# Unread products in TensorE's queue, ahead of four kinds of step of a decoder kernel

## The chip, the cores and the metric

The kernel runs on one core of one Trainium2 chip. The metric is the device time of one execution in microseconds. Before the change the median of three runs is 313.0 us (311.0 to 313.9).

## The reference

One decoder layer over x of 4 batches x 512 rows x 128 columns and a context of 4 x 77 x 128, in three parts, each followed by a residual and a normalisation:

```python
x = layernorm(x + attn(x))            # 16 heads of 8, q and k normalised, causal softmax, W_out
x = layernorm(x + xattn(x, ctx))      # 8 heads of 64 over 77 context rows, Wq, Wk, Wv, Wo, bo
x = layernorm(x + ffn(x))             # activations and weights rounded to 8 bits, silu(gate) * up, down
```

In the cross attention the kernel multiplies out the weights and the context first. A[b] = Wq Wk' ctx' gives the scores of all 8 heads as one product with x (128 x 616), and VO[b] = ctx Wv Wo (616 rows, with bo as one more) gives the output as one product with the probabilities.

## The kernel before

A batch has T = 4 tiles of 128 rows. Self attention is cut into 16 units of 4 heads (4 units to a batch) and 96 score steps. Every engine walks through one list of steps, ORDER, that is written by hand as numbers on a common time axis and sorted once. Each engine issues its own part of each step, so the order within an engine's queue is fixed, and engines meet through semaphores alone.

On TensorE the score products of batch b + 1 (`scores`, L1142, into the two halves of `ring`), the products of probabilities and values (`heads_a` and `heads_b`, L1153, into `avb`) and the turning of their results (`o_turn`, L1098) stand interleaved with what remains of batch b. That remainder is, in order:

- `o_full`: four 128 x 128 turns of the attention output `o_nat`, which VectorE wrote (L823); ScalarE copies the result to `o_full` (L581).
- `w_out`: the output projection (L1253). VectorE adds the residual and takes statistics, POOL the inverse root, VectorE normalises X (L697).
- `x1T`: four turns of the normalised X; ScalarE copies them to `x1T`, a part of the tile `late` (L588).
- for each of the batch's four tiles: `cross`, two score products with A (L1267); VectorE subtracts the maxima, ScalarE takes the exponential, VectorE the sums, and POOL divides (L467, tile `s`); `pT`, the turns of the probabilities in two steps (L1098 and L1276), copied by ScalarE into `p2T`, also a part of `late` (L600, L605); `cross_out`, five accumulating products with VO (L1285); VectorE adds the residual.

For the last batch nothing of a next batch is left to stand between, and its four tiles use memory of their own. Batch 2's remainder also shares its stretch with `fwT`, the turning of the rounded weights of the last part (L1202), which VectorE prepares in `wk_sb`.

All small products of TensorE write into three banks that go round in ORDER's order (`take`). Before a step writes, `take` waits until the reader of the bank's last holder is done. A wait in TensorE's queue holds up everything behind it.

`X` is the residual stream, `identb` a bf16 identity of 128 x 128 that the kernel holds from the start.

Of the kernel before, what the change touches and what calls it, by code (L numbers as in the profile page):

```python
# [12 lines left out]
P = 128  # L13
# [13 lines left out]
def decoder_kernel(nc, x, ctx_in, w_qkv, q_scale, k_scale, w_out, wq, wk, wv, wo, bo,  # L27
                   clip_x, clip_down, w_gate, w_up, w_down, out):
    B, S, D = x.shape
    M = ctx_in.shape[1]  # L30
    T = S // P
# [24 lines left out]
    with es:  # L56
# [7 lines left out]
        X = sb("X", [P, NT, D])  # L64
        ident = sb("ident", [P, P])
        identb = sb("identb", [P, P], BF16)
# [17 lines left out]
        o_nat = sb("o_nat", [P, T, D])  # L84
# [991 lines left out]
        def _(pe):  # L1076
# [19 lines left out]
            def turn(to, views):  # L1096
                for t, view in enumerate(views):
                    last = pe.transpose(to[:, t * P:(t + 1) * P], view, ident[:, :])  # L1098
                return last

            def pair_turn(work, b, j):
                for a in range(2):
                    for t in range(T):
                        last = pe.transpose(work.bitcast(BF16)[:, a * S + t * P:a * S + (t + 1) * P],
                                            stack_pairs[:, a, t, j, :], identb[:, :])
                return last
# [103 lines left out]
            for kind, n in ORDER:  # L1210
# [32 lines left out]
                elif kind == "guard":  # L1243
                    row_maxima(n)
                elif kind == "o_full":
                    pe.wait_ge(o_normed, G * (n + 1))
                    turn(take("o_full", n), [o_nat[:, t, :] for t in range(T)]).then_inc(of_psum, 1)
                elif kind == "w_out":
                    pe.wait_ge(of_ready, n + 1)
                    pe.wait_ge(wo_in, 16)  # L1250
# [3 lines left out]
                                         start=True, stop=True)  # L1254
                    last.then_inc(wout_psum, 1)
                elif kind == "x1T":
                    pe.wait_ge(x1_ready, n + 1)
                    turn(take("x1T", n), [X[:, n * T + t, :] for t in range(T)]).then_inc(x1T_psum, 1)
                elif kind == "prep":
                    prep(n)  # L1260
                elif kind == "fwT":
                    weight_turn(n)
                elif kind == "cross":
                    tile, a = divmod(n, 2)
                    b, t = divmod(tile, T)
                    pe.wait_ge(x1T_ready, b + 1)
                    pe.matmul(take("cross", n)[:, 0:CM // 2], x1T[:, t * P:(t + 1) * P],  # L1267
                              A[:, b, a * (CM // 2):(a + 1) * (CM // 2)], start=True, stop=True).then_inc(s2_psum, 1)
                elif kind == "pT":
                    tile, last_chunk = divmod(n, 2)  # L1270
                    pe.wait_ge(p2_ready, tile + 1)
                    work = take("pT", n)
                    if not last_chunk:
                        turn(work, [s2_of(tile)[:, c * P:(c + 1) * P] for c in range(CHUNKS - 1)]).then_inc(p2T_psum, 1)
                    else:
                        pe.transpose(work[0:LAST, 0:P], s2_of(tile)[:, (CHUNKS - 1) * P:CM],  # L1276
                                     ident[:, :]).then_inc(p2T_psum, 1)
                elif kind == "cross_out":
                    b = n // T
                    pe.wait_ge(p2T_ready, 2 * (n + 1))  # L1280
                    pe.wait_ge(vo_in[b], 16 * 3)
                    work = take("cross_out", n)
                    for c in range(CHUNKS):
                        r = P if c < CHUNKS - 1 else LAST + 1
                        last = pe.matmul(work[:, 0:D], p2T_of(n)[0:r, c, :], VO[0:r, b, c, :], start=(c == 0),  # L1285
                                         stop=(c == CHUNKS - 1))
                    last.then_inc(x2_psum, 1)
# [73 lines left out]
```

## Time and profile before

| | us |
|---|---|
| median of 3 runs | 313.0 (311.0 to 313.9) |
| the profiled execution | 310.82 |
| its span, first to last instruction | 309.1 |
| TensorE busy with products (PE) | 212.4, 69% |
| TensorE busy with weight loads (PEld) | 119.8, 39% |
| VectorE busy (DVE) | 191.4, 62% |
| ScalarE busy (ACT) | 167.4, 54% |
| GpSimd busy (POOL) | 103.2, 33% |
| mean granted clock of TensorE | 0.843 of full |

No engine is busy for the whole span. The chain that ended last passes through TensorE for 34% of the span and through VectorE for 21%. A row of the timeline gives a step's start, its length from the first start to the last end, the engine, the line and the operation, what is written and read with the shapes, the number of records merged into the row, and in brackets how long the engine had been idle before it and what ended that.
### The profile page before, as it was taken

The page shows a single profiled execution, that of the slowest core. Times are in us where ns is not written, and L with a number is a line of the kernel's source. Part 1 is how long each engine was busy: PE and PEld are TensorE (multiplying, and loading weights), DVE is VectorE, ACT ScalarE, POOL GpSimd, SP SyncE. Part 2 cuts the span into 40 slices and gives each one's busy share as a digit, 9 for nine tenths or more (in the row PEclk, how much of TensorE's full clock was granted, in tenths as well). Part 3 has the DMA queues.
Part 4 walks back from the last instruction along what each step waited for, and adds up shares of the span by engine and source line. Part 5 has one row for each costly group of instructions (what it writes and reads, how often), then busy time and mean ns, then how long its engine had stood idle before and what let it go on. Part 6 is the DMA issues. An engine that isn't in the chain of part 4 may idle for free.

```text
span 309.1 us, 4627 instructions
## 1 busy us (share of the span) xinstructions
PE 212.4 (69%) x1529; PEld 119.8 (39%) x1529; DVE 191.4 (62%) x566; ACT 167.4 (54%) x268; POOL 103.2 (33%) x160
## 2 busy tenths in 40 slices
PE   0677987694969996968986859987538651742410
PEld 0345762132334654433544434455325541311310
DVE  0488669425955566866655686654535837596972
ACT  1174666587666768457767345874101410975343
POOL 6030135233540535414363224344210423340231
PEclk9999997598698999589999778999955995785555
DMA  4700134993292000097000000000000000000022
GB/s 134 209 0 3 41 86 122 124 197 108 48 171 56 2 1 2 1 173 102 0 2 2 1 0 2 0 2 0 0 4 0 0 0 0 0 2 0 1 68 68
DMA packets 37460, 13.38 MB, mean 43 GB/s; under 512 B 25859, under 2 KB 37051, under 8 KB 37435
## 3 DMA queue, kind: packets, MB, share of 16 engines
q1 hardware_dynamic: 36680, 12.51, 19.4%
q10 hardware_dynamic: 755, 0.55, 0.6%
q8 instruction: 14, 0.23, 0.3%
q14 instruction: 11, 0.09, 0.1%
HBM read 4.45 MB, written 2.31 MB: 22 GB/s over the span
## 4 chain that ended last, share of the span: by engine, by line
PE 34%; DVE 21%; ACT 8%; issue 8%; POOL 4%; POOLq 0%; DVEq 0%; ACTq 0%
PE avb L1153 6%; PE banks L1285 6%; PE banks L1098 6%; PE banks L1267 4%; PE ring L1142 4%; DVE X L697 3%; ACT PT L520 3%; DVE stat L691 3%; PE banks L1253 2%; DVE hmaxs L1019 2%; PE ring L1267 1%; DVE QK L1027 1%; POOL rstd L462 1%; POOL rstd L498 1%; DVE mv L685 1%
## 5 line engine op out<-in xcount | busy, mean ns | idle before, releaser
L520 ACT ACTIVATE PT<-ring 128x1024 f32<-128x1024 f32 x64 | 64.9, 1022 | 42.8 <-PE ring L1142 42.8
L436 POOL TENSOR_SCALAR_AFFINE_SELECT PT<-PT 128x256 f32<-128x256 f32 (+1 forms) x96 | 46.6, 518 | 35.3 <-ACT PT L523 35.3
L1153 PE MATMUL avb<-PT,v_aug 128*32 128x128 f32 (+3 forms) x512 | 48.0, 498 | 1.8 <-POOL PT L436 1.8
L1142 PE MATMUL ring<-QK 51*128 51x384 bf16 (+3 forms) x256 | 36.5, 327 | 5.8 <-ACT PT L520 5.0
L467 POOL TENSOR_TENSOR s<-s,srec 128x616 f32<-128x616 f32 x12 | 14.6, 1217 | 42.7 <-DVE srec L971 42.7
L1142 PEld LDWEIGHTS ring<-QK 51*128 51x128 bf16 x256 | 10.7, 95 | 37.2 <-ACT PT L520 17.4
L1153 PEld LDWEIGHTS avb<-PT,v_aug 128*32 128x32 f32 x512 | 14.4, 118 | 22.4 <-issue 17.3
L1285 PE MATMUL banks<-VO,late 128*128 128x128 f32 (+1 forms) x120 | 18.6, 308 | 4.1 <-ACT late L605 4.1
L523 ACT ACTIVATE PT<-ring 128x512 f32<-128x512 f32 x32 | 19.1, 598 | 0.3 <-PE ring L1142 0.3
L1285 PEld LDWEIGHTS banks<-VO,late 128*128 128x128 f32 (+1 forms) x120 | 16.5, 214 | 6.4 <-ACT late L605 6.0
L1267 PE MATMUL banks<-A,late 128*128 128x308 f32 x52 | 18.6, 472 | 0.0
L895 DVE TENSOR_REDUCE smax<-banks 128x4 f32<-128x308 f32 x26 | 12.2, 468 | 9.1 <-PE banks L1267 9.0
L969 DVE TENSOR_REDUCE ssum<-s 128x8 f32<-128x616 f32 x12 | 9.5, 792 | 12.2 <-ACT s L591 12.2
L1231 PE MATMUL banks<-w_qkv_sb,xT 128*128 128x384 f32 x32 | 15.1, 575 | 2.5 <-DVE xT L918 2.5
L1098 PE MATMUL banks<-ident,X 128*128 128x128 f32 x32 | 6.5, 338 | 15.1 <-DVE X L697 8.0
L576 ACT ACTIVATE oT_sb<-avb 128x512 f32<-128x512 f32 x16 | 9.6, 598 | 13.4 <-PE avb L1153 13.4
L697 DVE TENSOR_SCALAR X<-X,mv,rstd 128x128 f32<-128x128 f32 x32 | 11.0, 412 | 6.2 <-POOL rstd L462 3.9
L820 DVE RECIPROCAL rden<-banks 128x16 f32<-128x16 f32 x16 | 4.0, 247 | 17.3 <-PE banks L1098 17.3
L679 DVE BATCH_NORM_STATS2 stat<-qkv_nat 128x6 f32<-128x128 f32 x32 | 7.7, 282 | 10.3 <-ACT qkv_nat L536 10.3
L536 ACT ACTIVATE qkv_nat<-banks 128x384 f32<-128x384 f32 x16 | 7.9, 494 | 11.4 <-PE banks L1231 11.4
L462 POOL TENSOR_TENSOR rstd<-mv,neg_half 128x4 f32<-128x4 f32 x4 | 4.0, 1008 | 27.9 <-DVE mv L687 27.9
L1333 PE MATMUL banks<-wdT,NS 128*128 128x128 bf16 (+1 forms) x48 | 5.8, 312 | 10.5 <-DVE NS L1045 10.5
(186 smaller groups left out, 440.2 us busy)
## 6 DMA issues: line engine op xcount, KB each, us to landing
X<-in_x_dram SPq DMA_DIRECT2D x4, 256.0 KB, 7.3
VO<-vo_d SPq DMA_DIRECT2D x4, 256.0 KB
out_dram<-X SPq DMA_DIRECT2D x4, 256.0 KB, 2.3
vo_d<-late SPq DMA_DIRECT2D x2, 308.0 KB
vo_d<-s SPq DMA_DIRECT2D x2, 308.0 KB
QK<-NS SPq DMA_TRANSPOSE x24, 3.4
wk_sb<-in_L_xattn_Wk_dram SPq DMA_DIRECT2D x1, 256.0 KB, 8.0
wv_sb<-in_L_xattn_Wv_dram SPq DMA_DIRECT2D x1, 256.0 KB, 8.6
```

The source lines that it names most:

```text
L436: last = pool.affine_select(out=v, in_=v, pattern=[[0, v.shape[1]], [1, P]], compare_op=ALU.is_ge, fill=0.0, base=0, channel_multiplier=-1)
L467: pool.tensor_tensor(pr, pr, srec[:, :].unsqueeze(2).broadcast_to([P, CH, M]), ALU.mult).then_inc(p2_ready, 1)
L520: nc.scalar.activation(PT[:, s % NPT, 1024 * r:1024 * r + w], ring[:, n % 2, 0:w], ACT.Exp).then_inc(probs_ready, 1)
L523: nc.scalar.activation(PT[:, s % NPT, 2048:2560].rearrange("p (a n) -> p a n", a=2), ring[:, n % 2, :].rearrange("p (a n) -> p a n", a=2)[ ...
L697: last = v.tensor_scalar(view, view, mv[:, j, 0:1], rstd[:, j:j + 1], ALU.subtract, ALU.mult)
L895: after(v.tensor_reduce(smax[:, a, :], sc, AX.X, ALU.max))
L1098: last = pe.transpose(to[:, t * P:(t + 1) * P], view, ident[:, :])
L1142: last = pe.matmul(ring[:, n % 2, 512 * a + col:512 * a + col + S - kt * P], QK[at, b % 2, 1, j, kt * P:(kt + 1) * P], QK[at, b % 2, 0, j, ...
L1153: last = pe.matmul(avb[32 * j:32 * j + 32, kt * P:S], v_aug[:, b % 2, kt, h * VW:h * VW + 32], PT[:, (2 * u + j // 2) % NPT, col:col + S - ...
L1231: pe.matmul(take("qkv", n)[:, 0:3 * D], xT[:, t * P:(t + 1) * P], w_qkv_sb[:, :], start=True, stop=True).then_inc(qkv_psum, 1)
L1267: pe.matmul(take("cross", n)[:, 0:CM // 2], x1T[:, t * P:(t + 1) * P], A[:, b, a * (CM // 2):(a + 1) * (CM // 2)], start=True, stop=True). ...
L1285: last = pe.matmul(work[:, 0:D], p2T_of(n)[0:r, c, :], VO[0:r, b, c, :], start=(c == 0), stop=(c == CHUNKS - 1))
```

## The change

A helper `spin` issues n bf16 products of the identity with itself, repeated to 512 columns, into the bank that the next step has just taken. The step's own first product starts the bank afresh, so nobody reads what they leave; the text calls them fillers below. They stand in TensorE's queue behind the wait for the bank and ahead of the wait for the step's data:

- 5 ahead of `o_full` and 5 ahead of `x1T`, in batches 0, 1 and 2;
- 4 ahead of the first part of `pT`, and 3 ahead of `cross_out`, for the first and the last tile of batches 0, 1 and 2.

In `pT` and `cross_out` the wait for the bank moves ahead of the wait for the data, for all tiles. The instructions of the other engines, and their order, are the same.

```diff
--- before.py
+++ after.py
@@ -1098,6 +1098,12 @@
                     last = pe.transpose(to[:, t * P:(t + 1) * P], view, ident[:, :])
                 return last
 
+            def spin(work, n):
+
+                for _ in range(n):
+                    pe.matmul(work, identb[:, :], identb[:, :].unsqueeze(1).broadcast_to([P, 4, P]), start=True,
+                              stop=True)
+
             def pair_turn(work, b, j):
                 for a in range(2):
                     for t in range(T):
@@ -1243,8 +1249,10 @@
                 elif kind == "guard":
                     row_maxima(n)
                 elif kind == "o_full":
+                    work = take("o_full", n)
+                    spin(work, 5 if n < B - 1 else 0)
                     pe.wait_ge(o_normed, G * (n + 1))
-                    turn(take("o_full", n), [o_nat[:, t, :] for t in range(T)]).then_inc(of_psum, 1)
+                    turn(work, [o_nat[:, t, :] for t in range(T)]).then_inc(of_psum, 1)
                 elif kind == "w_out":
                     pe.wait_ge(of_ready, n + 1)
                     pe.wait_ge(wo_in, 16)
@@ -1254,8 +1262,10 @@
                                          start=True, stop=True)
                     last.then_inc(wout_psum, 1)
                 elif kind == "x1T":
+                    work = take("x1T", n)
+                    spin(work, 5 if n < B - 1 else 0)
                     pe.wait_ge(x1_ready, n + 1)
-                    turn(take("x1T", n), [X[:, n * T + t, :] for t in range(T)]).then_inc(x1T_psum, 1)
+                    turn(work, [X[:, n * T + t, :] for t in range(T)]).then_inc(x1T_psum, 1)
                 elif kind == "prep":
                     prep(n)
                 elif kind == "fwT":
@@ -1268,8 +1278,10 @@
                               A[:, b, a * (CM // 2):(a + 1) * (CM // 2)], start=True, stop=True).then_inc(s2_psum, 1)
                 elif kind == "pT":
                     tile, last_chunk = divmod(n, 2)
+                    work = take("pT", n)
+                    if not last_chunk and tile < LATE:
+                        spin(work, 4 if tile % T in (0, T - 1) else 0)
                     pe.wait_ge(p2_ready, tile + 1)
-                    work = take("pT", n)
                     if not last_chunk:
                         turn(work, [s2_of(tile)[:, c * P:(c + 1) * P] for c in range(CHUNKS - 1)]).then_inc(p2T_psum, 1)
                     else:
@@ -1277,9 +1289,11 @@
                                      ident[:, :]).then_inc(p2T_psum, 1)
                 elif kind == "cross_out":
                     b = n // T
+                    work = take("cross_out", n)
+                    if n < LATE:
+                        spin(work, 3 if n % T in (0, T - 1) else 0)
                     pe.wait_ge(p2T_ready, 2 * (n + 1))
                     pe.wait_ge(vo_in[b], 16 * 3)
-                    work = take("cross_out", n)
                     for c in range(CHUNKS):
                         r = P if c < CHUNKS - 1 else LAST + 1
                         last = pe.matmul(work[:, 0:D], p2T_of(n)[0:r, c, :], VO[0:r, b, c, :], start=(c == 0),
```

Two places in TensorE's queue, with the semaphores that each instruction waits for. The first is the turn of probabilities of batch 0's first tile, `pT` (s: probabilities), behind a unit's last products into avb. Before:

```order
L1153 MATMUL avb<-PT,v_aug 32x128 x4
L1098 MATMUL banks<-ident,s 128x128 [waits s2_ready,p2_ready]
L1098 MATMUL banks<-ident,s 128x128 x3
L1276 MATMUL banks<-ident,s 104x128 [waits s2_ready,p2_ready]
L1098 MATMUL banks<-ident,X 128x128 [waits s2_ready,x_in3]
L1098 MATMUL banks<-ident,X 128x128 x3
L1142 MATMUL ring<-QK 128x256 [waits probs_ready]
```

With the change:

```order
L1159 MATMUL avb<-PT,v_aug 32x128 x4
L1104 MATMUL banks<-identb 128x512 [waits s2_ready]
L1104 MATMUL banks<-identb 128x512 x3
L1098 MATMUL banks<-ident,s 128x128 [waits p2_ready]
L1098 MATMUL banks<-ident,s 128x128 x3
L1288 MATMUL banks<-ident,s 104x128 [waits p2_ready,s2_ready]
L1098 MATMUL banks<-ident,X 128x128 [waits s2_ready,x_in3]
L1098 MATMUL banks<-ident,X 128x128 x3
L1148 MATMUL ring<-QK 128x256 [waits probs_ready]
```

Four fillers (L1104) stand between, with the bank's wait on the first of them and the data's wait still on the turn. Everything behind, the next scores too, stands behind the fillers.

The second is the output product of batch 1's last tile, `cross_out` (VO), behind the scores of 256 columns and the turn of the rounded weights (wk_sb). Before:

```order
L1142 MATMUL ring<-QK 128x256 [waits probs_ready]
L1142 MATMUL ring<-QK 128x256
L1202 MATMUL banks<-identb,wk_sb 128x128 [waits fw_quant]
L1202 MATMUL banks<-identb,wk_sb 128x128
L1202 MATMUL banks<-identb,wk_sb 128x96
L1285 MATMUL banks<-VO,late 128x128 [waits p2T_ready,vo_in1]
L1285 MATMUL banks<-VO,late 128x128 x4
```

With the change:

```order
L1148 MATMUL ring<-QK 128x256 [waits probs_ready]
L1148 MATMUL ring<-QK 128x256
L1208 MATMUL banks<-identb,wk_sb 128x128 [waits fw_quant]
L1208 MATMUL banks<-identb,wk_sb 128x128
L1208 MATMUL banks<-identb,wk_sb 128x96
L1104 MATMUL banks<-identb 128x512 [waits p2T_ready]
L1104 MATMUL banks<-identb 128x512 x2
L1299 MATMUL banks<-VO,late 128x128 [waits vo_in1,p2T_ready]
L1299 MATMUL banks<-VO,late 128x128 x4
```

Three fillers stand behind the weights' turn, and so behind its wait for VectorE.

## Rows read from the trace of the kernel before

**Rows 1.** The page's 40 slices: granted clock of TensorE in tenths.

```profile
PEclk9999997598698999589999778999955995785555
```

**Rows 2.** Sums by stretch: span, busy (count) by engine, PEclk, DMA.

```profile
88.90:92.30 3.40, 1.31 (x26) 0.55 (x18) 2.19 (x7) 1.81 (x3) 3.04 (x6) 1.00 1.23 142
92.30:95.70 3.40, 3.39 (x12) 2.17 (x12) 0.55 (x2) 1.38 (x2) 0.59 (x2) 0.50 0.80 153
97.00:119.00 22.00, 21.79 (x168) 12.62 (x167) 13.33 (x43) 16.23 (x28) 9.22 (x13) 1.00 0.01 1
119.60:123.00 3.40, 1.03 (x9) 0.61 (x7) 2.73 (x8) 3.40 (x7) 2.51 (x4) 1.00 0.00 0
123.00:129.80 6.80, 6.46 (x32) 3.05 (x36) 5.91 (x17) 3.71 (x6) 1.95 (x3) 0.50 0.00 0
136.70:140.00 3.30, 3.30 (x17) 1.34 (x15) 1.86 (x9) 1.95 (x3) 0.00 (x0) 0.50 1.37 176
170.80:174.20 3.40, 3.12 (x15) 2.55 (x15) 0.87 (x4) 0.00 (x0) 0.00 (x0) 0.50 0.01 2
181.00:187.80 6.80, 5.49 (x29) 3.88 (x33) 5.09 (x17) 3.03 (x5) 0.00 (x0) 0.50 0.00 0
```

**Rows 3.** Waits of TensorE, whole span: total us, times, longest.

```profile
PE banks L1098 <- DVE o_nat L823: 5.4, 3, 2.1
...
PE banks L1202 <- DVE wk_sb L871: 4.1, 2, 2.5
...
PE banks L1098 <- POOL s L467: 3.7, 3, 1.6
```

**Rows 4.** Timeline of TensorE, last part: start, us, instruction, count, idle before.

```profile
265.24 1.06 PE L1320 MATMUL ring<-NS,wgT 128*128 128x512 bf16 x2
...
266.10 0.51 PE L1320 MATMUL avb<-NS,wgT 128*96 128x512 bf16 x1
...
272.08 0.38 PE L1320 MATMUL avb<-NS,wgT 128*96 128x512 bf16 x1
...
272.29 0.38 PE L1320 MATMUL banks<-NS,wgT 128*96 128x512 bf16 x1
```

**Rows 5.** Timeline of TensorE, post-attention work of batch 0.

```profile
84.42 0.66 PE L1098 MATMUL banks<-ident,o_nat 128*128 128x128 f32 x4
...
85.76 1.16 PE L1253 MATMUL banks<-w_out_sb,o_full 128*128 128x128 f32 x8 [0.23 <-ACT o_full L581]
...
92.31 1.11 PE L1098 MATMUL banks<-ident,X 128*128 128x128 f32 x4 [2.10 <-DVE X L697]
...
95.92 0.39 PE L1142 MATMUL ring<-QK 51*128 51x384 bf16 x4
...
101.74 0.66 PE L1098 MATMUL banks<-ident,s 128*128 128x128 f32 x4
...
104.48 1.28 PE L1285 MATMUL banks<-VO,late 128*128 128x128 f32 x10
...
123.34 2.51 PE L1285 MATMUL banks<-VO,late 128*128 128x128 f32 x10 [1.66 <-ACT late L605]
```

**Rows 6.** Timeline of TensorE, post-attention work of batch 1.

```profile
136.27 1.76 PE L1253 MATMUL banks<-w_out_sb,o_full 128*128 128x128 f32 x8 [0.25 <-ACT o_full L581]
...
143.09 0.66 PE L1098 MATMUL banks<-ident,X 128*128 128x128 f32 x4 [0.80 <-DVE X L697]
...
145.15 0.39 PE L1142 MATMUL ring<-QK 51*128 51x384 bf16 x4
```

**Rows 7.** Timeline of TensorE, post-attention work of batch 2.

```profile
182.31 1.12 PE L1098 MATMUL banks<-ident,o_nat 128*128 128x128 f32 x4 [1.58 <-DVE o_nat L823]
...
184.12 2.07 PE L1253 MATMUL banks<-w_out_sb,o_full 128*128 128x128 f32 x8
...
191.25 0.66 PE L1098 MATMUL banks<-ident,X 128*128 128x128 f32 x4 [0.56 <-DVE X L697]
...
217.29 1.38 PE L1285 MATMUL banks<-VO,late 128*128 128x128 f32 x10 [0.74 <-ACT late L605]
```

## The prediction

> **What bounds the kernel now.** I began with the page's slices for the granted clock [rows 1]: between a quarter and three quarters of the span it dips again and again below full speed, to between 5 and 8 tenths in a slice. TensorE has two levels, 1.2 and 2.4 GHz, so these are slices in which it spent part of the time at the lower one. The sums by stretch show what came before and what it cost [rows 2]. From 88.9 us TensorE was busy 1.31 of 3.40 us, and the next 3.40 us were granted half the clock with the engine working all the time (3.39). It is the same at 119.6 (1.03 of 3.40 busy, then 6.80 us at half clock), and further stretches at half clock begin at 136.7, 170.8 and 181.0. Between them lies another regime: from 97 to 119 us TensorE is busy 21.79 of 22.00 us at full clock. There TensorE itself is the bound, and anything put into its queue is added to the end.
>
> Then the waits of TensorE, and its timeline around the four kinds of place that the change touches. The waits that a filler could use are for o_nat (three, longest 2.1 us), for the normalised x (2.10, 0.80 and 0.56 us), for the probabilities at a batch's last tiles (three, 3.7 us in all), and for a copy of ScalarE before the output product (1.66 us) [rows 3, 5, 6].
>
> **What a filler costs.** One is a bf16 product of 512 columns on the full array. At full clock such products follow each other 0.21 us apart (272.08 to 272.29, of 128x512 bf16). At half clock two take 0.86 (265.24 to 266.10), 0.43 each [rows 4]. I take half of that, 0.215, for one at full clock. So 3, 4 and 5 fillers are 0.64, 0.86 and 1.08 us, and twice that at half clock. There are 72: 3 times 5 before attention output, 3 times 5 before normalised x, 6 times 4 before probabilities, 6 times 3 before output products. At full clock they add 72 x 0.215 = 15.5 us of TensorE's time. The Trainium skill, "TensorE: Matmul & The Clock Gate", section "Back-to-back issue gap", gives a sustained 131 ns for 512 columns beside 216 ns for an isolated gap. By the 131 the 29 fillers that I find on the path (below) would be 2.4 us cheaper, and the sum 0.6 us in place of 3.0. The row at 272 shows 0.21, so this trace agrees with the larger figure.
>
> **The sum, place by place.** A filler is free where TensorE waits for data anyway, and costs its full time where it does not. A stretch at half clock that is avoided gives back what lies on the path.
> - *Attention output, batch 0* (84.42): no wait stands before it [rows 5]. The scores behind it feed ScalarE, and its own copy and the output projection follow. +1.08.
> - *Normalised x, batch 0* (92.31): a wait of 2.10 hides the five. They fill the idle end of the stretch in which the clock was lost, so I take it that the clock is kept. From this turn to the next scores of 384 columns it is 92.31 to 95.92 = 3.61 us at half clock. The same steps in batch 1 at full clock are 143.09 to 145.15 = 2.06 [rows 5, 6]. -1.55.
> - *First tile of batches 0, 1 and 2*: in batch 0 the turn of probabilities (101.74) and the output product (104.48) stand without a wait [rows 5], in the stretch where TensorE is full; batches 1 and 2 have the same two steps without a wait. 4 + 3 fillers are 1.50, three times: +4.50. Swapping the order of bank and data here is worth nothing, since both were there already.
> - *Last tile of batch 0*: the turn waits for POOL (longest such wait 1.6 [rows 3]) and hides its four; the output product (123.34) waits 1.66 and hides its three. If they keep the clock, the product takes 1.38 in place of 2.51 [rows 5]; 1.38 is what the one at 217.29 took at full clock [rows 7]. What TensorE saves after it disappears in the next wait, that for o_nat, which VectorE ends. -1.13.
> - *Attention output, batch 1*: the 2.1 us wait for o_nat hides the five. If the clock holds, the projection at 136.27 takes 1.16 (as at 85.76) in place of 1.76 [rows 5, 6]: -0.60. The saving behind it widens the wait of 0.80 at 143.09 enough for the five there. 0.
> - *Last tile of batch 1*: the turn's four are hidden. The output product's three come behind the turn of the quantised weights, which itself waits 2.5 us for wk_sb [rows 3], so they start only when that is over. +0.64.
> - *Attention output, batch 2* (182.31): the wait is 1.58, and the clock has fallen at 181.0 [rows 2, 7]. Five at half clock are 2.15, so +0.57. They also bring back the clock earlier, and the projection at 184.12 could take 1.16 in place of 2.07: -0.91. Together -0.34.
> - *Normalised x, batch 2* (191.25): the wait is 0.56 and the five are 1.08. Between 0 (if TensorE arrives earlier) and +0.52 I take the middle, +0.26.
> - *Last tile of batch 2*: waits of up to 1.6 for POOL and 0.74 at 217.29 [rows 3, 7]; the bank of the second is freed by a copy that comes late. Between 0 and +0.64, nearer the first: +0.20.
>
> Batch 3 gets none. No other engine's queue changes and no DMA is added. In sum 1.08 - 1.55 + 4.50 - 1.13 - 0.60 + 0.64 - 0.34 + 0.26 + 0.20 = 3.06, **+3.0 us**. The fillers on the path with their full time are 5 + 7 x 3 + 3 = 29. The trace does not show what a filler adds by standing between products of another shape. It is nothing at least; at most I take one more filler's 0.21 at each of the nine places above, 1.9 us. I take nothing, since neighbours of other shapes follow each other without a listed wait in [rows 5], and keep the 1.9 for the high end.
>
> The profiled execution took 310.82 us, 2.2 below the median of 313.0. Executions of the same program lie between 310.8 and 313.9, so where the clock falls need not be the same in each, and I set the sum on the median: **316.0 us**. On the profiled execution it would be 313.8.
>
> **Rivals.**
> - *The clock is kept and all of it counts* (faster). The five stretches at half clock from 92.3 to 187.8 hold 3.39 + 6.46 + 3.30 + 3.12 + 5.49 = 21.8 us of TensorE's time [rows 2]; at full clock at best half, 10.9 saved. Against it stand the unhidden fillers, 1.08 + 4.50 + 0.64 + 0.52 + 0.20 = 6.9. That is -4.0: 309.0. It decides itself at the waits that follow each stretch: if o_nat and x come earlier too, this case holds. Against it: VectorE ends these waits, and its work does not shorten. Chance 0.10.
> - *The clock falls all the same* (slower). Fillers too short to hold it leave the costs alone, and at half clock where it had fallen: 1.08 + 4.50 + 0.28 (1.08 less 0.80, batch 1) + 1.29 + 0.57 + 0.52 + 0.64 = 8.9, so 321.9. For it: at 181.0 the clock falls before the fillers begin, and stays low although TensorE works 5.49 of 6.80 us. Against it: they more than double the work in the weak stretches. Chance 0.12.
> - *The first tiles absorb their fillers.* If another engine sets the pace there, the 4.50 goes and -1.4 remains: 311.6. For it: ScalarE's copies are waited for at the later tiles. Against: 21.79 of 22.00 busy. Chance 0.10.
> - *Successive fillers overlap*, as score products do: four of them, 1,024 columns together, take 0.39 us from the first's start to the last's end at 95.92 [rows 5], less than two products of 512 columns need by spacing alone. Half the price on 29 fillers is -3.1: 312.9. Against: full-array products at 272.08 do not overlap. Chance 0.06. The 131 ns of the Trainium skill, "TensorE: Matmul & The Clock Gate", section "Back-to-back issue gap", would lead here too.
>
> **How the numbers follow.** The forecast has 0.62 and ends between 314 and 318.5, about half of it on either side of 316.1. A measurement of this kernel can't tell less than about 1% from no change: 309.9 to 316.1. Within 1% are 0.31 of the forecast, 0.09 of the absorbed first tiles, 0.06 of the overlap and 0.01 of the faster rival: 0.47. Slower are 0.31 and 0.12: 0.43. Faster are 0.09 and 0.01: 0.10. The range from 311.0 to 319.0 leaves out the faster rival, most of the slower one, and little else.
>
> **What would show it.** In the changed profile: granted clock full at 92 to 96 and at 123 to 130 (right), or half there (second rival). The turn of probabilities and the output product of each batch's first tile begin later by some 1.5 us, with no idle time in front, and what follows is later too; if scores and exponentials there stand as before, the third rival holds. Waits for o_nat and x shrink by what the fillers fill. Fillers 0.21 us apart. The prediction is wrong if the clock also changes its course after 225 us, in the last batch, which has no fillers: a shift of some us in when work falls could give or take a stretch there, and nothing in this sum covers it.

## The result and the profile after

The changed kernel takes 312.21 us (median of 22 executions, 309.24 to 314.02). The kernel before, executed beside it, takes 310.44 (also 22, 307.65 to 313.9). The ratio is 1.0069, 95% interval [1.0042, 1.0097]: 2.1 us slower, between 1.3 and 3.0. Ratios here and below leave out executions more than 1.5% above the fastest of their kernel, so one can differ from that of the medians. The forecast was 316.0 us, in a range from 311.0 to 319.0, with +3.0 for the change itself.

The profiled execution of the changed kernel took 314.02 us (span 312.3), the longest of its 22. Its slices, to be read beside [rows 1]:

```profile
PEclk9999999599699999999999779999995995695555
```

One slice is 7.8 us. From slice 12 to 22 the clock is now full, where [rows 1] dips at slices 13, 17 and 18. The sums by stretch (span, then busy time and count for PE, PEld, DVE, ACT and POOL, PEclk, DMA) give the edges of that and of what follows, to be read beside [rows 2]:

```profile
83.40:172.20 88.80, 77.83 (x613) 41.45 (x611) 55.51 (x167) 59.53 (x92) 35.87 (x59) 1.00 0.29 49
172.20:175.60 3.40, 2.94 (x13) 2.31 (x14) 0.71 (x3) 0.00 (x0) 0.00 (x0) 0.51 0.01 2
...
182.50:185.90 3.40, 3.40 (x12) 1.50 (x13) 3.23 (x12) 1.02 (x1) 0.00 (x0) 0.50 0.02 5
...
230.20:233.60 3.40, 0.09 (x1) 0.00 (x0) 2.11 (x10) 0.00 (x0) 0.97 (x1) 1.00 0.00 0
233.70:240.50 6.80, 4.88 (x12) 3.28 (x13) 3.31 (x9) 0.91 (x2) 0.00 (x0) 0.50 0.00 0
```

Full clock holds for 88.8 us from 83.4. It is lost at 172.2, behind the wait for the rounded weights, and at 182.5, behind the next such wait; each time for 3.4 us, where 181.0 had held it down for 6.8 [rows 2]. It is lost again at 233.7, in the last batch, after a stretch with 0.09 us of work. In the kernel before, the same views put that last fall earlier and make it longer:

```profile
225.40:239.00 13.60, 8.36 (x22) 6.01 (x23) 6.75 (x22) 1.31 (x2) 1.01 (x1) 0.50 0.01 2
```

Now TensorE's timeline after (start, us, instruction, count, idle before and who ended it). Fillers are L1104. Batch 0, beside [rows 5]:

```profile
84.95 1.24 PE L1104 MATMUL banks<-identb 128*128 128x512 bf16 x5
86.03 0.60 PE L1098 MATMUL banks<-ident,o_nat 128*128 128x128 f32 x4
...
91.70 1.25 PE L1104 MATMUL banks<-identb 128*128 128x512 bf16 x5
93.86 0.66 PE L1098 MATMUL banks<-ident,X 128*128 128x128 f32 x4 [0.91 <-DVE X L697]
...
95.92 0.39 PE L1148 MATMUL ring<-QK 51*128 51x384 bf16 x4
...
101.75 1.04 PE L1104 MATMUL banks<-identb 128*128 128x512 bf16 x4
102.62 0.60 PE L1098 MATMUL banks<-ident,s 128*128 128x128 f32 x4
...
105.31 0.81 PE L1104 MATMUL banks<-identb 128*128 128x512 bf16 x3
105.96 1.28 PE L1299 MATMUL banks<-VO,late 128*128 128x128 f32 x10
...
124.76 1.38 PE L1299 MATMUL banks<-VO,late 128*128 128x128 f32 x10 [0.92 <-ACT late L605]
```

Here are all three cases of a filler. At 84.95 and 101.75 nothing idles around the group: 5 take 1.08 from their start to that of the turn, 4 take 0.87, 3 take 0.65, or 0.216 each. At 91.70 five stand inside the wait for X, and 0.91 of the wait is left behind them: free. At 124.76 a wait of 0.92 is left too, and the product takes 1.38 where it had taken 2.51 [rows 5].

Batches 1 and 2, beside [rows 6, 7]:

```profile
136.86 1.16 PE L1261 MATMUL banks<-w_out_sb,o_full 128*128 128x128 f32 x8 [0.25 <-ACT o_full L581]
...
143.39 0.66 PE L1098 MATMUL banks<-ident,X 128*128 128x128 f32 x4 [0.90 <-DVE X L697]
...
172.66 0.47 PE L1208 MATMUL banks<-identb,wk_sb 128*128 128x128 bf16 x3 [2.47 <-DVE wk_sb L871]
172.93 1.48 PE L1104 MATMUL banks<-identb 128*128 128x512 bf16 x3
174.20 1.98 PE L1299 MATMUL banks<-VO,late 128*128 128x128 f32 x10
...
183.42 2.31 PE L1104 MATMUL banks<-identb 128*128 128x512 bf16 x5
185.53 0.78 PE L1098 MATMUL banks<-ident,o_nat 128*128 128x128 f32 x4
...
187.00 1.16 PE L1261 MATMUL banks<-w_out_sb,o_full 128*128 128x128 f32 x8 [0.25 <-ACT o_full L581]
...
193.66 0.66 PE L1098 MATMUL banks<-ident,X 128*128 128x128 f32 x4 [0.59 <-DVE X L697]
...
220.99 1.38 PE L1299 MATMUL banks<-VO,late 128*128 128x128 f32 x10
...
229.13 1.16 PE L1261 MATMUL banks<-w_out_sb,o_full 128*128 128x128 f32 x8 [0.69 <-ACT o_full L581]
```

The three behind the weights' turn cost 1.27 (172.93 to 174.20), since the clock had just fallen; the five at 183.42 cost 2.11, 0.42 each. In the last line, in the batch without fillers, the projection takes 1.16. Before, it took

```profile
225.38 2.08 PE L1253 MATMUL banks<-w_out_sb,o_full 128*128 128x128 f32 x8 [0.69 <-ACT o_full L581]
```

The change thus reaches into a batch that gets no fillers.

### The profile page after: what moved, and what is told of

Its sections match the earlier page's. It is cut to its first block, busy times and chain, and to the rows that moved or that the text cites. A ratio compares the mean times of both kernels' runs of the same rounds, so it can differ in the third digit from the quotient of the medians.

```text
span 312.3 us, 4760 instructions
## 1 busy us (share of the span) xinstructions
PE 219.5 (70%) x1601; PEld 122.2 (39%) x1601; DVE 192.2 (62%) x566; ACT 167.4 (54%) x268; POOL 103.6 (33%) x160
## 4 chain that ended last, share of the span: by engine, by line
PE 22%; DVE 21%; issue 7%; ACT 5%; POOL 4%; POOLq 0%; DVEq 0%; ACTq 0%
PE banks L1098 4%; PE banks L1299 3%; PE avb L1159 3%; DVE X L697 2%; DVE stat L691 2%; PE banks L1104 2%; DVE hmaxs L1019 2%; PE banks L1277 2%; PE ring L1148 2%; PE ring L1277 1%; DVE QK L1027 1%; ACT PT L520 1%; POOL rstd L498 1%; PE banks L1261 1%; DVE mv L685 1%
## 5 line engine op out<-in xcount | busy, mean ns | idle before, releaser
L1159 PE MATMUL avb<-PT,v_aug 128*32 128x128 f32 (+3 forms) x512 | 45.2, 476 | 1.8 <-POOL PT L436 1.8
L1148 PE MATMUL ring<-QK 51*128 51x384 bf16 (+3 forms) x256 | 34.9, 313 | 5.7 <-ACT PT L520 5.0
L1104 PE MATMUL banks<-identb 128*128 128x512 bf16 x72 | 20.3, 408 | 0.4 <-DVE o_nat L823 0.4
L1299 PE MATMUL banks<-VO,late 128*128 128x128 f32 (+1 forms) x120 | 16.6, 287 | 2.8 <-DVE s L900 1.8
L1299 PEld LDWEIGHTS banks<-VO,late 128*128 128x128 f32 (+1 forms) x120 | 15.5, 200 | 5.8 <-ACT late L605 2.9
L1237 PE MATMUL banks<-w_qkv_sb,xT 128*128 128x384 f32 x32 | 15.8, 599 | 2.6 <-DVE xT L918 2.6
L1277 PE MATMUL banks<-A,late 128*128 128x308 f32 x52 | 17.7, 453 | 0.0
L697 DVE TENSOR_SCALAR X<-X,mv,rstd 128x128 f32<-128x128 f32 x32 | 11.7, 431 | 6.2 <-POOL rstd L462 3.9
## 6 DMA issues: line engine op xcount, KB each, us to landing
vo_d<-late SPq DMA_DIRECT2D x2, 308.0 KB
vo_d<-s SPq DMA_DIRECT2D x2, 308.0 KB
```

Source lines behind the costliest of these rows:

```text
L697: last = v.tensor_scalar(view, view, mv[:, j, 0:1], rstd[:, j:j + 1], ALU.subtract, ALU.mult)
L1104: pe.matmul(work, identb[:, :], identb[:, :].unsqueeze(1).broadcast_to([P, 4, P]), start=True, stop=True)
L1148: last = pe.matmul(ring[:, n % 2, 512 * a + col:512 * a + col + S - kt * P], QK[at, b % 2, 1, j, kt * P:(kt + 1) * P], QK[at, b % 2, 0, j, ...
L1159: last = pe.matmul(avb[32 * j:32 * j + 32, kt * P:S], v_aug[:, b % 2, kt, h * VW:h * VW + 32], PT[:, (2 * u + j // 2) % NPT, col:col + S - ...
L1237: pe.matmul(take("qkv", n)[:, 0:3 * D], xT[:, t * P:(t + 1) * P], w_qkv_sb[:, :], start=True, stop=True).then_inc(qkv_psum, 1)
```

## Experiments

Every run stood beside the kernel before, whose medians lay between 310.0 and 310.9; "us" behind a ratio is that part of 310.4. All kernels with fewer or more fillers hold the moved waits too, so a difference to the kernel before always includes what these cost. The theory: a filler costs its 0.215 us where TensorE has work, nothing where it waits, and is worth what the kept clock gives back; so the seven at each first tile make the change slow. The first rival: the first tiles absorb their fillers or successive ones overlap. The second: the moved waits have a price of their own.

### Which places cost: first tiles alone, and all but them

Fillers at the first tile of batches 0 to 2 alone (against the change):

```diff
-spin(work, 5 if n < B - 1 else 0)                     # o_full and x1T
+spin(work, 0)
-spin(work, 4 if tile % T in (0, T - 1) else 0)
+spin(work, 4 if tile % T == 0 else 0)
-spin(work, 3 if n % T in (0, T - 1) else 0)
+spin(work, 3 if n % T == 0 else 0)
```

> Fillers only at the first tile of batches 0, 1 and 2 (4 before the turn of probabilities, 3 before the output product), 21 of the 72. Prediction's theory: +1.5 us a batch, +4.5 us against before. Rival 'first tiles absorb their fillers': 0 us. Rival 'the fillers cost less than 0.215 us each on the path' (the reason for +1.8 measured in place of +3.0): about +3.3 us.

Measured: 316.25 us (6 executions), ratio 1.0165 [1.0113, 1.0217], +5.1 us. Then the rest without them:

```diff
-spin(work, 4 if tile % T in (0, T - 1) else 0)
+spin(work, 4 if tile % T == T - 1 else 0)
-spin(work, 3 if n % T in (0, T - 1) else 0)
+spin(work, 3 if n % T == T - 1 else 0)
```

> All fillers of the change but those of the first tiles (51 of the 72). Prediction's theory: 3.06 - 4.50 = -1.4 us against before, and a granted clock at least as high as with the change. Rival 'first tiles absorb': the same +1.8 us as the change. Rival 'the clock falls all the same': +1 us or more.

Measured: 311.24 us (12), ratio 0.9963 [0.9915, 1.0010], -1.15 us, an interval that still holds no change; the ratio rests on six of the twelve, and by the medians it is +0.9. So the first tiles cost, and the rest does not clearly gain. The two together make +4.0, more than the change's +2.1. But both hold the moved waits, which alone took some +2.0 (the mean of three runs further down): counted once, some +2 is left, and the parts add up within the noise.

### The price of one filler: doubled at the first tiles

```diff
-spin(work, 4 if tile % T in (0, T - 1) else 0)
+spin(work, (8, 0, 0, 4)[tile % T])
-spin(work, 3 if n % T in (0, T - 1) else 0)
+spin(work, (6, 0, 0, 3)[n % T])
```

> The change with twice the fillers at the first tiles (8 and 6 in place of 4 and 3), 21 more than the change. Prediction's theory (0.215 us each, all on the path): +4.5 us against the change, so +6.6 us against before. Rival 'part of each first tile's fillers is absorbed behind' (3.3 us a set, the difference of the change and of the change without them): +5.4 us against before. Rival 'absorbed': +2.1 us.

Measured: 316.30 us (6), ratio 1.0206 [1.0157, 1.0254], +6.4 us. The 21 added fillers cost 6.4 - 2.1 = 4.3, 0.20 each. Their timeline:

```profile
101.22 1.90 PE L1104 MATMUL banks<-identb 128*128 128x512 bf16 x8
102.96 0.60 PE L1098 MATMUL banks<-ident,s 128*128 128x128 f32 x4
...
105.65 1.46 PE L1104 MATMUL banks<-identb 128*128 128x512 bf16 x6
106.94 1.28 PE L1299 MATMUL banks<-VO,late 128*128 128x128 f32 x10
```

Eight delay the turn by 1.74, six the product by 1.29, 0.22 each. The rows show neither absorption nor overlap.

### Fillers only where TensorE waits

No first tiles, no attention output of batch 0, no output product of batch 1's last tile:

```diff
-spin(work, 5 if n < B - 1 else 0)                     # o_full
+spin(work, 5 if n in (1, 2) else 0)
-spin(work, 4 if tile % T in (0, T - 1) else 0)
+spin(work, 4 if tile % T == T - 1 else 0)
-spin(work, 3 if n % T in (0, T - 1) else 0)
+spin(work, 3 if n % T == T - 1 and n // T != 1 else 0)
```

> Fillers only where TensorE waits: before the normalised x of batches 0 to 2, before attention output of batches 1 and 2, at the last tiles of batches 0 and 2, and before the last turn of probabilities of batch 1. Left out: first tiles, attention output of batch 0, last output product of batch 1. Prediction's theory: 3.06 - 4.50 - 1.08 - 0.64 = -3.2 us against before, faster than before and than the change. Rival 'the clock falls all the same': 0 us. Rival (gains end in the waits for VectorE): -1 us at most.

Measured: 307.10 us (6), ratio 0.9881 [0.9839, 0.9923], -3.7 us: faster than both kernels. The sums by stretch:

```profile
85.00:129.00 44.00, 39.40 (x314) 21.04 (x314) 30.11 (x89) 32.47 (x52) 19.51 (x30) 1.00 0.23 39
132.80:177.00 44.20, 36.98 (x315) 19.61 (x314) 27.65 (x89) 27.94 (x42) 17.41 (x30) 1.00 0.20 33
181.00:221.00 40.00, 34.51 (x290) 18.66 (x288) 21.93 (x68) 21.88 (x35) 15.23 (x25) 1.00 0.01 1
```

From 85 to 221 the clock is lost for two short stretches only. Normalised x alone (no fillers but the three times five):

```diff
-spin(work, 5 if n < B - 1 else 0)                     # o_full
+spin(work, 0)
-spin(work, 4 if tile % T in (0, T - 1) else 0)
+spin(work, 0)
-spin(work, 3 if n % T in (0, T - 1) else 0)
+spin(work, 0)
```

> Only the five fillers before the normalised x of batches 0, 1 and 2; no others. Prediction's theory: -1.55 at batch 0 where the clock is kept, +0.1 to +0.3 at batch 1 (wait 0.80, clock not kept ahead of it), +0.3 at batch 2: about -1.1 us against before. Rival 'the clock falls all the same': +0.3 to +0.8 us.

Measured: 309.25 us (12), ratio 0.9965 [0.9933, 0.9997], -1.1 us. That is the expected number, but it was worked out with the moved waits at nothing; against the moved waits alone the fifteen fillers are worth some 3 us, so part of the agreement is luck. And the change without its two other places on the path:

```diff
-spin(work, 5 if n < B - 1 else 0)                     # o_full
+spin(work, 5 if n in (1, 2) else 0)
-spin(work, 3 if n % T in (0, T - 1) else 0)
+spin(work, 3 if n % T in (0, T - 1) and n != 7 else 0)
```

> The change without two of its costly places: the five before attention output of batch 0 and the three before the last output product of batch 1 (64 of the 72 fillers stay, the first tiles among them). Prediction's theory: 1.08 and 0.64 us less than the change (in the change's profile the three ran at half clock, 1.27 us, which makes it 2.35 less): +2.1 - 1.7 to 2.35 = -0.3 to +0.4 us against before. Rival (places of the scores' path do not count, only the first tiles do): +2.1 us, as the change.

Measured: 312.91 us (12), ratio 1.0005 [0.9962, 1.0048], +0.2 us; the medians say +2.6. Executions between 308.0 and 314.4 leave this run undecided.

### The moved waits alone, three times, and an unchanged kernel, twice

No fillers; the bank's wait ahead of the data's at all four kinds of step, as in the change:

```diff
-spin(work, 5 if n < B - 1 else 0)                     # likewise the other three
+spin(work, 0)
```

> No fillers at all; only the wait for the bank stands ahead of the wait for the data in the turns of probabilities and in the output products. Prediction's theory (the change's +1.8 us is the price of fillers where TensorE has no wait, less what the clock gives back): 0.0 us against before, clock as before. Rival (the moved waits are part of the loss): up to +1.8 us.

Measured: 311.73 us (12), ratio 1.0041 [1.0010, 1.0072], +1.3 us, where 0 was expected. A second time:

> Moved waits alone, no fillers, a second time, because the unchanged kernel came out at 0.997 and this one at 1.004. If moving the waits costs nothing: a ratio between 0.994 and 1.004. If it costs 0.4%: 1.004 again, with an interval that leaves out 1.000.

Measured: 312.09 us (9), ratio 1.0067 [1.0042, 1.0092], +2.1 us. A third time:

> The moved waits alone, no fillers, a third time. If the longer gaps count: +1 to +2 us against before and against the unchanged kernel of this call. If not: 0, as far off as the unchanged kernel.

Measured: 312.17 us (12), ratio 1.0088 [1.0056, 1.0121], +2.7 us. The kernel before with nothing but a line of comment more:

```diff
+# the same kernel
```

> The kernel before, unchanged but for a comment in its first line. If the +0.4% of the moved waits alone is the spread of executions, this shows a ratio between 0.997 and 1.005 too, with single times between 307.6 and 314.3. If moving the waits costs something, this shows 1.000 within 0.2%.

Measured: 309.14 us (12), ratio 0.9973 [0.9938, 1.0007]. A second time:

> The kernel before with another comment line: 0, and a second look at how far from 1 an unchanged kernel comes out.

Measured: 310.51 us (12), ratio 0.9997 [0.9962, 1.0031]. So three runs of the moved waits lie on the slow side, as far as the change itself, and two of an unchanged kernel do not. They also got less clock: the mean granted clock of an execution had a median of 0.835, 0.833 and 0.833 of full in the three, of 0.842 to 0.843 in the kernel before beside them, and of 0.846 and 0.842 in the unchanged one. With two levels, 0.01 less is 2% more of the time at half clock, some 6 us, in which at most 3 are lost: an estimate from these figures, enough for what was measured. One more thing in the trace goes with the moved waits. Before, the turn of probabilities of batch 0's last tile starts 0.05 us after POOL's division ends (119.43 + 1.22 = 120.65):

```profile
119.43 1.22 POOL L467 TENSOR_TENSOR s<-s,srec 128x616 f32<-128x616 f32 x1 [1.13 <-DVE srec L971]
...
120.70 0.66 PE L1098 MATMUL banks<-ident,s 128*128 128x128 f32 x4 [1.05 <-POOL s L467]
```

With the moved waits (second run) it starts 0.15 after it (118.06 + 1.21 = 119.27):

```profile
118.06 1.21 POOL L468 TENSOR_TENSOR s<-s,srec 128x616 f32<-128x616 f32 x1 [1.13 <-DVE srec L972]
...
119.42 0.63 PE L1099 MATMUL banks<-ident,s 128*128 128x128 f32 x4 [1.12 <-POOL s L468]
```

I made a theory of it: this gap, at every moved step, is the price. It fell. From VectorE's first row maximum of batch 0 to its last residual of that batch (the DVE timeline), the kernel before needs 125.95 - 96.02 = 29.93 us:

```profile
96.02 0.48 DVE L895 TENSOR_REDUCE smax<-banks 128x4 f32<-128x308 f32 x1 [1.12 <-PE banks L1267]
...
125.95 0.29 DVE L974 TENSOR_TENSOR X<-banks,X 128x128 f32<-128x128 f32 x1 [0.72 <-PE banks L1285]
```

and the moved waits (second run) 124.60 - 94.72 = 29.88, no longer:

```profile
94.72 0.48 DVE L896 TENSOR_REDUCE smax<-banks 128x4 f32<-128x308 f32 x1 [1.06 <-PE banks L1278]
...
124.60 0.29 DVE L975 TENSOR_TENSOR X<-banks,X 128x128 f32<-128x128 f32 x1 [0.75 <-PE banks L1300]
```

The mean granted clock is 0.95 in both stretches, so the clock does not hide a difference. What the gap does cost stands at the turn of X, where TensorE waits 2.18 us for batch 0's in place of 2.10 [rows 5]:

```profile
91.10 1.09 PE L1099 MATMUL banks<-ident,X 128*128 128x128 f32 x4 [2.18 <-DVE X L698]
```

### The old order of waits put back where no fillers stand

For all four kinds of step, `fill` being the number of fillers:

```diff
-work = take("x1T", n)
-spin(work, fill)
-pe.wait_ge(x1_ready, n + 1)
+if fill:
+    work = take("x1T", n)
+    spin(work, fill)
+pe.wait_ge(x1_ready, n + 1)
+if not fill:
+    work = take("x1T", n)
```

> The change with all its 72 fillers, but with the waits in the order of before (data, then bank) wherever no fillers stand: the middle tiles, the second part of the turns, and batch 3. Theory: with the bank's wait first, the data's wait ends as an instruction of TensorE's sequencer ahead of the product, and the product starts 0.10 to 0.15 us after the data instead of 0.05; that is 0.09 us at the steps with two waits and 0.05 at those with three. Undone at one attention output, one normalised x, one turn of probabilities of batch 3 and eight output products without fillers, it gives -0.6 to -0.7 us against the change, so about +1.4 us against before, and 0.05 us from data to product at each of these steps in the trace. Rival (the moved waits cost nothing, e1 and e10 are spread): as the change, +2.1 us, and no change of these gaps.

Measured: 313.54 us (6), ratio 1.0142 [1.0100, 1.0184]: +4.4, no gain. So it ran again, with the change beside it on the same chip. The change:

> The change itself once more, beside the three others of this call on one chip. If chips and executions alone make the differences of under one per cent, it should lie anywhere from 0 to +4 us; as measured so far +2.1.

Measured: 312.96 us (7), ratio 1.0095 [1.0059, 1.0131], +2.9. The moved waits alone, on the same chip, had 1.0088: the 72 fillers add +0.2 to them, and the two intervals leave about 1.5 us on either side. With the old order put back:

> The change with the old order of waits wherever no fillers stand, beside the change on the same chip. If the longer gaps between data and product cost time on the path, it ends 0.5 to 0.8 us before the change of this call (some eight output products by 0.047 and three turns by 0.092 us). If its earlier 1.0142 was the kernel's own, it ends 1 to 2 us behind the change. If that was where the clock happened to fall, the two lie within 1 us.

Measured: 313.56 us (6), ratio 1.0124 [1.0092, 1.0157], +3.8: again no gain. The traces of the two agree up to the last batch. The last projection starts at 229.03 in the change and at 229.01 with the old order put back. Then the change (timeline of TensorE):

```profile
247.08 0.60 PE L1099 MATMUL banks<-ident,PT 128*128 128x128 f32 x4
```

With the old order put back:

```profile
248.44 0.60 PE L1099 MATMUL banks<-ident,PT 128*128 128x128 f32 x4
```

At 229 us they are 0.02 apart, at this turn 1.36. Between lies a stretch that the second spends at half clock and the first does not (sums by stretch; the change, then the other):

```profile
243.90:247.20 3.30, 2.85 (x21) 2.53 (x22) 3.13 (x8) 1.37 (x3) 1.52 (x2) 1.00 0.00 0
```

```profile
243.90:247.20 3.30, 3.02 (x9) 2.47 (x10) 2.16 (x6) 1.37 (x3) 1.44 (x2) 0.50 0.00 0
```

So the order of the waits costs little directly, under 0.1 us at a step that TensorE waits for. What the totals show goes with where the clock falls. That in all three runs the moved waits alone came out slow, and had less clock, is measured; that their starts some 0.05 to 0.1 us later push the clock into a worse course is argued, not shown. Nor is it shown how much of their price is in the change: the parts above add up with it, and undoing the order at the steps without fillers gained nothing.

### More waits filled

Fillers in the last batch alone:

```diff
-spin(work, 5 if n < B - 1 else 0)                     # o_full
+spin(work, 5 if n == B - 1 else 0)
-spin(work, 5 if n < B - 1 else 0)                     # x1T
+spin(work, 12 if n == B - 1 else 0)
```

(and 0 at `pT` and `cross_out`)

> Fillers only in the last batch, where the change has none: 5 before attention output and 12 before the normalised x of batch 3, where TensorE waits 1.70 and 4.55 us; in the profile of before the clock is low from 225.4 to 239.0. If the clock is kept there: the output projection 1.16 in place of 2.08 and twelve score products at full clock, -1.5 to -3 us against before. If it falls all the same: 0 us.

Measured: 309.51 us (12), ratio 0.9946 [0.9907, 0.9986], -1.7 us; by the medians it is -0.8. The last batch is worth some filling although nobody's next batch stands behind it. The kernel with fillers only in waits, with six more ahead of `bound`, the turn of the row maxima (qk_max), which waits 2.22 us at 133.13 in the changed kernel:

```diff
 elif kind == "bound":
+    work = take("bound", n)
+    spin(work, (0, 6, 0, 6)[n])
     pe.wait_ge(bound_ready, n + 1)
-    work = take("bound", n)
```

> The version with fillers only where TensorE waits (-3.7 us measured), and six more before the turns of the norms' maxima (bound) of batches 1 and 3, where TensorE waits for qk_max (1.74 us before, up to 3.3 with the change). Prediction's theory: both are hidden, and the clock that falls beside them is kept for part of the stretches at 55 and 130 us: -1 to -2 us more, so -4.7 to -5.7 against before. Rival 'the clock falls all the same there': -3.7 us, as without.

Measured: 307.67 us (6, 302.0 to 308.25), ratio 0.9776 [0.9714, 0.9838], -7.0 us. This ratio rests on two executions, of 302.0 and 304.04; the other four lie between 307.47 and 308.25, no faster than without the six (307.10), and by the medians it is -2.9. What the six are worth stays open. The same with the old order of waits at steps without fillers:

> The version with fillers only where TensorE waits and before bound of batches 1 and 3 (measured -7.0 us against before, its single times at about 302 and 308), with the waits in the order of before wherever no fillers stand. Theory: the cheaper waits give another -0.7 to -1 us, so -7.5 to -8 us. Rival (order costs nothing): -7.0 us again.

Measured: 305.85 us (6), ratio 0.9828 [0.9766, 0.9889], -5.3 us (-4.1 by the medians), within the interval of the last one. At last the earlier one with fillers in the last batch too:

```diff
-spin(work, 5 if n in (1, 2) else 0)                   # o_full
+spin(work, (0, 5, 5, 7)[n])
-spin(work, 5 if n < B - 1 else 0)                     # x1T
+spin(work, 5 if n < B - 1 else 16)
 elif kind == "w_out":
+    work = take("w_out", n)
+    spin(work, 2 if n == B - 1 else 0)
     pe.wait_ge(of_ready, n + 1)
     pe.wait_ge(wo_in, 16)
-    work = take("w_out", n)
```

> Fillers at every long wait: those of the run with fillers before the turn of row maxima (-7.0 us alone), and in the last batch 7 before attention output, 2 before the output projection and 16 before normalised x, all inside waits (the fillers of the last batch alone were worth -1.7). If the two gains add, -8 to -9 us. If the stretch at half clock of the last batch only moves to its cross attention, -6 to -7, no more than without them.

Measured: 302.52 us (6, 301.76 to 305.26), ratio 0.9729 [0.9688, 0.9770], -8.4 us (-8.3 by the medians), the fastest kernel of this study, with 80 fillers. The last batch in its timeline:

```profile
217.26 1.67 PE L1104 MATMUL banks<-identb 128*128 128x512 bf16 x7
219.12 0.66 PE L1098 MATMUL banks<-ident,o_nat 128*128 128x128 f32 x4 [0.19 <-DVE o_nat L823]
...
221.46 3.62 PE L1104 MATMUL banks<-identb 128*128 128x512 bf16 x16
226.17 0.66 PE L1098 MATMUL banks<-ident,X 128*128 128x128 f32 x4 [1.09 <-DVE X L697]
227.51 2.34 PE L1279 MATMUL ring<-A,late 128*128 128x308 f32 x8 [0.69 <-ACT late L588]
```

A wait is left behind both groups, so neither is paid for, and the eight score products with A take 2.34 us. The kernel before spends 4.47 on them:

```profile
233.81 4.47 PE L1267 MATMUL ring<-A,late 128*128 128x308 f32 x8 [0.69 <-ACT late L588]
```

## Why the prediction was right and wrong

The table holds, at the start of each step (at its end for `w_out`), how much later the changed kernel is than the kernel before: by the prediction's sum, and by the rows of the two profiled executions.

| step | forecast | measured |
|---|---|---|
| attention output, batch 0 (84.42, now 86.03) | +1.08 | +1.61 |
| scores behind normalised x, batch 0 (95.92, now 95.92) | -0.47 | 0.00 |
| first output product, batch 0 (104.48, now 105.96) | +1.03 | +1.48 |
| end of w_out, batch 1 (138.03, now 138.02) | -0.70 | -0.01 |
| normalised x, batch 1 (143.09, now 143.39) | -0.70 | +0.30 |
| end of w_out, batch 2 (186.19, now 188.16) | +1.10 | +1.97 |
| normalised x, batch 2 (191.25, now 193.66) | +1.36 | +2.41 |
| last output product, batch 2 (217.29, now 220.99) | +3.06 | +3.70 |
| end of w_out, batch 3 (227.46, now 230.29) | +3.06 | +2.83 |
| execution (310.82, now 314.02) | +3.06 | +3.20 |

**Right.** The price of a filler: 0.216 beside the forecast 0.215. The Trainium skill ("TensorE: Matmul & The Clock Gate", section "Back-to-back issue gap") gives 131 ns sustained beside 216 ns isolated; the rows at 84.95 and 101.75, groups of four and five in a row, agree with the larger. The bound at the first tiles: from the turn of probabilities to the output product TensorE falls back by 1.47, 1.36 and 1.35 us in the three batches (the output products at 104.48, 152.48 and 200.64, now 105.96, 154.15 and 204.42), 4.2 together, and doubling them cost 4.3, for a forecast of 4.50. The kept clock at 92 (2.06 us from turn to scores in place of 3.61), at 123 (1.38 in place of 2.51) and at 136 (1.16 in place of 1.76), each to the digit. Three rivals fell: the rows with doubled fillers refute absorption and overlap, the full clock from 83 to 172 us the one in which it falls all the same. Its argument that the fillers "more than double the work in the weak stretches" holds at 119.6 (1.03 and 1.50 more), not at 88.9 (1.31 and 1.08 more). That all of the clock's gain counts would have made the change faster.

**Wrong: the sum was set on the wrong base.** "I set the sum on the median: 316.0" took 313.0, the median of three executions. Twenty-two give 310.44. Of the 3.8 us by which 316.0 is too high, 2.6 are this.

**Wrong: the size of the change, +3.0 for a measured +2.1 [1.3, 3.0].** The terms of one execution were carried to the median, as if every execution had that course of the clock. The two profiled executions do differ by +3.20, near the sum; but that of the changed kernel is the longest of 22 and 1.8 above its own median, that of the kernel before only 0.4. The forecast of +3.0 lies at the upper end of the interval.

**Wrong: "Swapping the order of bank and data here is worth nothing."** The sum has this 0 at the first tiles and no term at all for the other steps whose waits moved. Inside a stretch it holds: 29.88 for 29.93 us over batch 0. Over whole executions the moved waits alone took +0.4, +0.7 and +0.9%, +1.3 to +2.7 us, with a granted clock lower by 0.01, and on one chip the change took hardly more (1.0095 beside 1.0088). If that price is in the change, the fillers come to about nothing in place of +3.06, the kept clock gave back more than the sum allowed, and the total near +3.0 is luck. Against it stands that undoing the order beside the fillers gained nothing. This stays open.

**Wrong: "Batch 3 gets none."** This left the last batch out of the sum, with the clause that it would be wrong if the clock changed its course there. It did: the fall moved from 225.4 to 233.7, past the projection, which now takes 1.16 in place of 2.08. That is the -0.9 between the third and second last rows of the table. That the total agrees nevertheless is a balance with what came in elsewhere: 0.53 us ahead of the first filler (TensorE reaches 84.95 in place of 84.42, without any change in the work ahead of it; the profiled executions of the unchanged kernel reach this step at 82.73 and 84.09), some 0.7 at normalised x of batches 1 and 2, and 0.37 behind the last projection.

**Wrong: "VectorE ends these waits, and its work does not shorten."** It became longer, which no term covers. At normalised x of batches 1 and 2 the fillers were hidden (0.90 and 0.59 of wait left), and yet X came 0.31 and 0.44 later behind the projection's end. VectorE's four normalisations of X took longer, beside more work of POOL (timelines of VectorE and POOL). Batch 1, before:

```profile
141.34 1.36 POOL L436 TENSOR_SCALAR_AFFINE_SELECT PT<-PT 128x512 f32<-128x512 f32 x3
141.41 1.62 DVE L697 TENSOR_SCALAR X<-X,mv,rstd 128x128 f32<-128x128 f32 x4 [1.13 <-POOL rstd L462]
```

With the change:

```profile
141.32 2.65 POOL L436 TENSOR_SCALAR_AFFINE_SELECT PT<-PT 128x512 f32<-128x512 f32 x6
141.39 1.94 DVE L697 TENSOR_SCALAR X<-X,mv,rstd 128x128 f32<-128x128 f32 x4 [1.13 <-POOL rstd L462]
```

In batch 2 it is 2.07 in place of 1.62, again with six of POOL's operations on PT beside in place of three. In the last batch, with none beside, the same four take 1.11:

```profile
230.84 1.11 DVE L697 TENSOR_SCALAR X<-X,mv,rstd 128x128 f32<-128x128 f32 x4 [1.13 <-POOL rstd L462]
```

So part of what the kept clock gave came back as a cost on another engine. That the scores, earlier at full clock, are what brings POOL's operations together is argued, not shown.

**Wrong in size: two terms.** *Last tile of batch 1*: +0.64 was the price at full clock, and the three ran at half: 1.27. The rows had shown it: [rows 2] has 170.8 to 174.2 at 0.50. As the product behind them then takes 1.98 in place of 2.47, the next scores (173.75, now 176.11) are 0.78 later than the weights' turn (171.08, now 172.66) had been. *Normalised x, batch 2*: +0.26 was taken as the middle of 0 and 0.52 for the fillers, and 0.59 of wait was left behind the five: 0, the lower end.

## What to carry to other kernels

Put unread products only where the trace shows the engine idle, count them so that a bit of the wait is left behind them, and give every long wait some, the last stage's too: at -2.7% with 80 fillers against +0.7% with 72 the place, not the number, decides. Run the rest of the edit without the fillers too, here the moved waits: without that run a cost of theirs is put down to the fillers. Price each group by the clock of the stretch in which it will stand. Where the clock falls at other moments from execution to execution, take the base from many of them, and believe nothing under half a per cent from one run.

## What the hardware showed that was not expected

- The same program spreads by 2% on one core: 307.63 to 314.32 over 23 executions of the kernel before. The profiled ones of them differ in which stretches TensorE spends at half clock: an unchanged kernel of 307.6 us had full clock at 92 us, where [rows 2] has half.
- Nearly the same work can come before a fall and before none: with 1.43 and 1.44 us of TensorE's work between 240.4 and 243.8, the clock then fell in the change with the old order put back, and stayed full in the change.
- VectorE's four normalisations of X take 1.11 us with no work of POOL beside them, 1.62 with three of its operations on PT and 1.94 to 2.07 with six, as the rows above and those of batch 2 show.
- With the bank's wait moved ahead, a turn starts 0.15 us after its data in place of 0.05, as the rows at 120.70 and 119.42 show.
